# Two feed-forward passes and an attention pass on one core: feed-forward chunks placed between attention's steps

### What does this kernel compute?

```python
x = x + 0.5 * L0_ffn(layernorm(x))     # 16 experts of 64, top 4 by groups, one shared of 128
x = x + L0_attn(layernorm(x))          # 16 heads of 8, causal, S = 512
x = x + 0.5 * L0_ffn(layernorm(x))     # the same weights once more
x = x + 0.5 * L1_ffn(layernorm(x))     # 8 experts of 512, top 1, capacity 256
x = x + L1_attn(layernorm(x))          # gated linear recurrence along S
x = x + 0.5 * L1_ffn(layernorm(x))
# x: 4 batches x 512 tokens x 128, float32; L0_ffn is dense over its experts:
y = einsum("nei,ne,ehi->nh", silu(x @ Wg) * (x @ Wu), cw, Wd) + shared(x)
```

### Which lines change?

The first 18 chunks stay in f0, 38 go singly between attention's steps (the second half of the first pass, and 20 of the second), the last 16 stay in f1. Scores, gates and ups take turns in one ring of five banks; the activations' ring in attention has five buffers. Routers, norms and projections move to steps of their own. The zeros in attention's operands, three transfers before, are twelve copies by ScalarE in f0.

```diff
-        ring0 = [act[:, i, :] for i in range(3)] + [pair[:, S * i:S * i + S] for i in range(4)] + \
-                [xd[:, :, :].rearrange("p t r -> p (t r)")[:, S * i:S * i + S] for i in range(2)]
+        spare = [xd[:, :, :].rearrange("p t r -> p (t r)")[:, S * i:S * i + S] for i in range(2)]
+        act5 = [act[:, i, :] for i in range(3)] + spare
+        act9 = act5 + [pair[:, S * i:S * i + S] for i in range(4)]
...
-        SL = [ps[:, i, :] for i in range(6)]
+        SL = [ps[:, i, :] for i in range(5)]
...
+        FIRST, LAST = 2 * NK, 6 * NK + 2
...
+        PAIR_AT = (1, 6, 16, 24, 32, 41, 50, 60, 77, 90, 98, 106, 114, 122, 131, 139, 147, 156, 168, 176)
+        UP_AT = [u for a, z in zip(PAIR_AT, PAIR_AT[1:]) for u in (a, (a + z) // 2)]
+        W_AT = [("f0", 6), ("f0", 10), ("at", 8), ("at", 40), ("at", 85), ("at", 130), ("at", 165), ("f1", 10)]
...
+            ups_of[n] = (("f0", n) if n < FIRST else ("at", UP_AT[n - FIRST]) if n < LAST else
+                         ("f1", n - LAST + (n >= 7 * NK)))
...
+        for n in range(FIRST, LAST):
+            b, k = divmod(n, NK)
+            u = UP_AT[n - FIRST]
+            w = u + 2
+            if k and W_AT[b][0] == "at":
+                w = max(w, W_AT[b][1] + 6 + k)
+            place(weighs_at, n, "at", w)
+            d = max(UP_AT[n - FIRST + 1] if n + 1 < LAST else u + 8, w + 3) + (3 if k == 0 else 0)
+            place(downs_at, n, *(("f1", 1) if b == 6 else ("at", d)))
...
+        front("f0", ST_AT, 0, {14: "S", 15: "A", 16: "T", 17: "Q K", 18: "V"})
+        front("at", ST_F0, 2, {1: "R", 2: "r0", 3: "r1", 4: "r2", 5: "r3", 6: "r4", 8: "W"})
+        front("at", ST_F0, 3, {24: "S", 26: "A", 28: "T", 32: "R", 34: "r0", 35: "r1", 36: "r2", 37: "r3", 38: "r4", 40: "W"})
+        front("at", ST_F1, 0, {70: "S", 72: "A", 74: "T", 77: "R", 78: "r0", 79: "r1", 80: "r2", 81: "r3", 82: "r4", 85: "W"})
+        front("at", ST_F1, 1, {110: "S", 112: "A", 115: "T", 122: "R", 124: "r0", 125: "r1", 126: "r2", 127: "r3", 128: "r4",
+                               130: "W"})
...
+            u = UN * HG * b
+            front("at", ST_AT, b, {u - 20: "S", u - 18: "A", u - 17: "T", u - 15: "Q", u - 14: "K", u - 12: "V"})
...
+        front("f1", ST_AT, B - 1, {2: "FT", 4: "PO"})
+        front("f1", ST_F1, B - 1, {4: "S", 5: "A", 6: "T", 7: "R r0", 8: "r1 r2", 9: "r3 r4", 10: "W"})
+        front("f1", ST_M0, 2, {10: "S", 11: "A", 12: "T", 13: "R1", 14: "m1", 15: "C m2", 16: "m3"})
...
+                for n in ups_at.get((key, i), ()):
+                    slots.append(("gate", n))
+                    slots.append(("unit", n))
+                    plan_pe.append(("up", 0, n))
+                for n in downs_at.get((key, i), ()):
+                    plan_pe.append(("dn", 0, n))
...
-            sp.wait_ge(qrow_zero, 1)
-            nothing = qrow[0][:, :].bitcast(F32).unsqueeze(1).broadcast_to([P, 8, S])
-            for dst in (arena_f[:, 4096:8192], arena_r[:, 0:4096].bitcast(F32), arena_r[:, 4096:8192].bitcast(F32)):
-                sp.dma_start(dst.rearrange("p (n s) -> p n s", s=S), nothing).then_inc(arena_zero, 16)
...
-                sc.activation(sil[:, n % 2, :], GU[n % 2][:, 0, :], ACT.Silu).then_inc(silu_done, 1)
+                sc.activation(sil[:, n % 2, :], bank_of[("gate", n)], ACT.Silu).then_inc(silu_done, 1)
+
+            def zero(n):
+                if n == 0:
+                    sc.wait_ge(qrow_zero, 1)
+                dst = (arena_f[:, 4096:8192], arena_r[:, 0:4096], arena_r[:, 4096:8192])[n // 4]
+                c = slice(1024 * (n % 4), 1024 * (n % 4) + 1024)
+                sc.copy(dst[:, c].rearrange("p (n s) -> p n s", s=S),
+                        qrow[0][:, :].bitcast(F32).unsqueeze(1).broadcast_to([P, 2, S])).then_inc(arena_zero, 1)
...
+            def slot(op):
+                k = slots.index(op)
+                if k >= len(SL):
+                    name, n = slots[k - len(SL)]
+                    pe.wait_ge({"P1": max_done, "P2": exp_done, "gate": silu_done, "unit": mul_done}[name], n + 1)
+                return bank_of[op]
+
+            def up(_, n):
+                b, k = divmod(n, NK)
+                x = part[ST_F1 if b >= B else ST_F0, b % B]
                 for h in range(2):
+                    dst = slot(("unit" if h else "gate", n))
                     if k == 0:
                         o = W_SH + P * h
                     else:
                         o = 1024 * ((k - 1) // 4) + 512 * h + P * ((k - 1) % 4)
                     c = slice(o, o + P)
-                    ins = three(GU[n % 2][:, h, :], wuh[:, c], wul[:, c], xh[part[st, b]][:, :], xl[part[st, b]][:, :])
+                    ins = three(dst, wuh[:, c], wul[:, c], xh[x][:, :], xl[x][:, :])
                 ins.then_inc(up_done, 1)
```

More of the change, by code:

```diff
@@ L192, in build @@
         cwx_zero = sem("cwx_zero")
-        wt_done, wt_read, cw_out, cw_in = sem("wt_done"), sem("wt_read"), sem("cw_out"), [sem(f"cw_in{i}") for i in range(CW_BUFS)]
+        cw_out, cw_in = sem("cw_out"), [sem(f"cw_in{i}") for i in range(CW_BUFS)]
         routed, sig_done = sem("routed"), sem("sig_done")
@@ L229, in put @@
             side.setdefault((key, i), []).append(op)
[L231 to L272, removed]
@@ L274, in build, with front @@
-        for b in range(1, B):
-            front("f1", NK * (b - 1) + (b == 1), ST_F1, b, L0_FRONT)
-        for b in range(B - 1):
[L277 to L281, removed]
+        def front(key, st, b, steps):
+            for i, names in steps.items():
+                for name in names.split():
+                    put(key, i, name, st, b)
@@ new lines, in build, with place @@
+        PAIR_AT = (1, 6, 16, 24, 32, 41, 50, 60, 77, 90, 98, 106, 114, 122, 131, 139, 147, 156, 168, 176)
+        UP_AT = [u for a, z in zip(PAIR_AT, PAIR_AT[1:]) for u in (a, (a + z) // 2)]
+        W_AT = [("f0", 6), ("f0", 10), ("at", 8), ("at", 40), ("at", 85), ("at", 130), ("at", 165), ("f1", 10)]
+        ups_at, weighs_at, downs_at, ups_of = {}, {}, {}, {}
+        def place(table, n, key, i):
+            table.setdefault((key, i), []).append(n)
+        for n in range(8 * NK):
+            ups_of[n] = (("f0", n) if n < FIRST else ("at", UP_AT[n - FIRST]) if n < LAST else
+                         ("f1", n - LAST + (n >= 7 * NK)))
+            place(ups_at, n, *ups_of[n])
@@ new lines, in build @@
+        for i, ns in {0: (0,), 9: (1,), 10: (2, 3), 11: (4, 5), 12: (6, 7), 13: (8,), 14: (9, 10), 15: (11, 12), 16: (13, 14),
+                      17: (15, 16), 18: (17,)}.items():
+            for n in ns:
+                place(weighs_at, n, "f0", i)
+        for i, ns in {2: (0,), 10: (1, 2), 11: (3, 4), 12: (5, 6), 13: (7, 8), 15: (9, 10), 16: (11, 12), 17: (13, 14),
+                      18: (15, 16), 19: (17,)}.items():
+            for n in ns:
+                place(downs_at, n, "f0", i)
@@ new lines, in build @@
+        for n in range(FIRST, LAST):
[7 more added lines that the diff above has]
+            place(downs_at, n, *(("f1", 1) if b == 6 else ("at", d)))
+        for n in range(LAST, 7 * NK):
+            place(weighs_at, n, "f1", n - LAST + 1)
+            place(downs_at, n, "f1", n - LAST + 2)
@@ new lines, in build @@
+        for i, ns in {12: (63,), 14: (64, 65), 15: (66,), 16: (67, 68), 17: (69,), 18: (70,), 19: (71,)}.items():
+            for n in ns:
+                place(weighs_at, n, "f1", i)
+        for i, ns in {13: (63,), 15: (64, 65), 16: (66,), 17: (67, 68), 18: (69,), 19: (70,), 20: (71,)}.items():
+            for n in ns:
+                place(downs_at, n, "f1", i)
+        for b in range(8):
+            (key, i), = (s for s, ns in downs_at.items() if NK * b + NK - 1 in ns)
+            put(key, i, "Y", ST_F1 if b >= B else ST_F0, b % B)
@@ new lines, in build @@
+        front("at", ST_M0, 1, {172: "S", 173: "A", 175: "T", 177: "R1", 178: "m1"})
+        front("f1", ST_M0, 1, {0: "C m2", 1: "m3"})
+        for j in range(TB):
+            put("at", 147 + 2 * j, "D", ST_M0, j)
+            put("f1", 3 + j // 2, "D", ST_M0, TB + j)
+        for b in range(1, B):
+            u = UN * HG * b
+            front("at", ST_AT, b, {u - 20: "S", u - 18: "A", u - 17: "T", u - 15: "Q", u - 14: "K", u - 12: "V"})
+        for g in range(NG):
+            put("at", UN * g + UN + 2, "M", ST_AT, g)
+            if g < NG - 1:
+                put("at", UN * g + V_LAG + 12, "OT", ST_AT, g)
@@ new lines, in build @@
+        for b in range(B - 1):
+            u = UN * HG * b
+            front("at", ST_AT, b, {u + 65: "FT", u + 68: "PO"})
+        put("f1", 1, "OT", ST_AT, NG - 1)
+        front("f1", ST_AT, B - 1, {2: "FT", 4: "PO"})
+        front("f1", ST_F1, B - 1, {4: "S", 5: "A", 6: "T", 7: "R r0", 8: "r1 r2", 9: "r3 r4", 10: "W"})
+        front("f1", ST_M0, 2, {10: "S", 11: "A", 12: "T", 13: "R1", 14: "m1", 15: "C m2", 16: "m3"})
+        for j in range(TB):
+            put("f1", 17 + j // 2, "D", ST_M0, NT - 2 * TB + j)
```

(205 more changed lines are left out.)

63 lines of the change are left out of this document (17 added, 46 removed).

### What did one profiled run look like?

The page is one execution under the profiler, slowest core; times in us unless marked ns, Lnnn a source line. Parts: engine busy times, 40 slices in busy tenths (PEclk is TensorE's granted clock), DMA queues, the critical chain, the costliest instruction groups (busy, mean ns, idle before and its releaser), DMA issues. The chain is left out here.

```text
span 643.2 us, 9616 instructions
## 1 busy us (share of the span) xinstructions
PE 539.6 (84%) x3287; PEld 384.0 (60%) x3287; DVE 415.3 (65%) x1239; ACT 249.9 (39%) x439; POOL 218.9 (34%) x239
## 2 busy tenths in 40 slices
PE   5757998986997997899998989888988996676893
PEld 3636987764444443554544878777847954355593
DVE  5658776356775676778743786877555736585481
ACT  4233242221663554566566344442312305520130
POOL 2007444321221122212223443637450641227244
PEclk8888999986998999999999998889998999875998
DMA  8984133513331521522234240405012130111300
GB/s 288 379 209 132 37 132 101 177 30 121 101 98 40 153 61 48 167 64 68 77 123 176 120 150 3 140 26 155 12 43 71 39 91 1 33 34 47 79 27 30
DMA packets 45328, 62.46 MB, mean 97 GB/s; under 512 B 5890, under 2 KB 22816, under 8 KB 45024
## 3 DMA queue, kind: packets, MB, share of 16 engines
q1 hardware_dynamic: 43232, 58.02, 29.0%
q0 software_dynamic: 2048, 3.83, 1.8%
HBM read 40.77 MB, written 15.07 MB: 87 GB/s over the span
## 5 line engine op out<-in xcount | busy, mean ns | idle before, releaser
L886 DVE TENSOR_REDUCE tile_max<-ps 128x4 f32<-128x512 f32 x160 | 104.4, 685 | 34.2 <-PE ps L1258 18.2
L624 ACT ACTIVATE sil<-ps 128x512 f32<-128x512 f32 x72 | 43.0, 597 | 96.9 <-PE ps L1142 95.1
L633 ACT ACTIVATE arena_f<-ps 128x512 f32<-128x512 f32 x112 | 62.2, 598 | 40.2 <-PE ps L1271 39.7
L1271 PE MATMUL ps<-arena_r,krow 128*128 128x512 f32 x160 | 72.6, 463 | 0.5 <-ACT arena_f L633 0.4
L1255 PE MATMUL ps<-arena_r,qrow 128*128 128x512 f32 x160 | 71.2, 459 | 1.3 <-DVE xs L878 1.1
L1402 PE MATMUL ps<-maskb,identb 128*128 128x512 bf16 x247 | 61.4, 410 | 6.6 <-ACT mgb L599 5.2
L1140 PE MATMUL ps<-xh,wuh 128*128 128x512 f32 x144 | 65.4, 454 | 1.6 <-DVE act L873 1.5
L1215 PEld LDWEIGHTS ps<-wds,act 128*128 128x128 f32 x384 | 53.8, 206 | 12.1 <-POOL act L524 7.7
L1215 PE MATMUL ps<-wds,act 128*128 128x128 f32 x384 | 54.6, 291 | 7.1 <-POOL act L524 7.1
L1142 PE MATMUL ps<-xl,wuh 128*128 128x512 f32 x144 | 59.9, 416 | 0.0
L1141 PE MATMUL ps<-xh,wul 128*128 128x512 f32 x144 | 59.4, 412 | 0.0
(11 more groups left out here) (201 smaller groups left out, 1152.7 us busy)
## 6 DMA issues: line engine op xcount, KB each, us to landing
xf<-cw_rows SPq DMA_DIRECT2D x44, 256.0 KB, 3.6
cwb_own<-cw_rows SPq DMA_DIRECT2D x20, 256.0 KB, 3.7
arena_r<-qrow SPq DMA_DIRECT2D x2, 2048.0 KB, 17.7
arena_f<-in_w SPq DMA_DIRECT2D x2, 2048.0 KB, 10.0
qrow<-q_rows SPq DMA_DIRECT2D x16, 192.0 KB
arena_r<-k_rows SPq DMA_DIRECT2D x64, 48.0 KB
krow<-k_rows SPq DMA_DIRECT2D x16, 192.0 KB
arena_r<-q_rows SPq DMA_DIRECT2D x64, 48.0 KB
```

Of the source, the lines that this page charges most:

```text
L624: sc.activation(sil[:, n % 2, :], GU[n % 2][:, 0, :], ACT.Silu).then_inc(silu_done, 1)
L633: sc.activation(pt[k][:, :, P * (t - k):P * (t - k) + P], src, ACT.Exp, scale=DH ** -0.5).then_inc(exp_done, 1)
L886: v.tensor_reduce(tile_max[g % 2][:, t, k, :], src, X, ALU.max).then_inc(max_done, 1)
L1271: pe.matmul(dst, krow[g % 2][:, P * k:P * k + P], qz[g % 2][:, :, P * t:P * t + P], start=True, stop=True).then_inc(p2_done, 1)
```

### How fast was the old version?

| | us |
|---|---|
| time, median of 3 (lowest to highest) | 645.96 (644.63 to 649.04) |
| the profiled execution: its time; its span | 644.97; 643.2 |
| busy in the span: PE, PEld, DVE, ACT, POOL | 539.6, 384.0, 415.3, 249.9, 218.9 |
| one tile maximum (DVE), one exponential, one SiLU (ACT) | 0.685, 0.598, 0.597 |
| one weighing (POOL), one product of gate and up (DVE) | 1.307, 0.684 |

### What happened to the run time?

New time over old: 1.0909, so slower.

The changed kernel takes 705.38 us (median of 4, 705.11 to 706.23) where the kernel before took 646.68 (median of 4, 644.63 to 649.04): a ratio of 1.0909, interval 1.0868 to 1.0949. It is slower by 59 us; the forecast was 24 us faster.

A forecast was written before the change was run, and what follows sets the result against it. The prediction took the attention stretch to be bound by no single engine, with ScalarE fullest after the change. Its terms, -44 before attention, -56 behind it and +76 within it, sum to -24 us: 622 us, range 598 to 647.

The forecast's parts named there:

- attention's growth of 76 us: Attention stretch: chunks moved in, with lone SiLUs' table loads and one five-bank ring, lengthen it from 206 to about 282 us.
- ScalarE's tables: Attention stretch: two table loads of 1.28 us per lone SiLU, adding 38 x (0.6 + 2 x 1.28) = 120 us of ScalarE.
- the engine that would be fullest: Attention stretch: ScalarE, at about 254 us busy, becomes the fullest engine after the change.
- forecast 95: Before attention: 18 of 36 chunks remain, so the first tile maximum comes at about 95 us, 44 us earlier.
- forecast 56: Behind attention: 16 of 36 chunks and the last batch's router chain remain, so the 120 us shrink by about 56.
- the forecast of 282 us for the stretch: Attention stretch: predicted length after the change, up from 206 us by 76.
- forecast 254: Attention stretch: ScalarE's busy time rises from 113 to about 254 us, from 38 lone SiLUs and five routers.
- The strongest way to the other side: Attention stretch: five banks leave no slack across a 3.2 us lone SiLU with loads; 122 us added undiluted, ending at about 668.

### Why was the prediction wrong?

**The step that failed: attention's growth of 76 us.** The prediction took the attention stretch, in which TensorE was busy for 181.6 of 202 us, as bound by no single engine. It made its estimate from ScalarE's tables and five banks, named ScalarE as the engine that would be fullest, and let the stretch grow by 76 us. From the first tile maximum to the last exponential it grew by 159, from 204.4 to 363.8 us. The parts around it came out as forecast: the first maximum at 94.2 us (forecast 95), and 53.5 us less between attention and the experts' store (forecast 56). The measured parts, -45 + 159.4 - 53.5 + 0.4, make the +61 us by which the two spans differ.

**The main cause: the stretch that took the chunks had hardly any free TensorE time.** With the ten products of a chunk put alone between the attention steps of the kernel before, at the same 38 places and with nothing waiting for them, the time rose from 646.3 to 715.7 us. A group of ten steps with scores alone went from 10.2 to 12.5 us with one set of products and to 14.8 with two: the full 2.3 us each. TensorE from the first maximum to the last exponential:

| kernel | stretch, us | busy | without work | granted clock |
|---|---|---|---|---|
| before | 204.4 | 181.6 | 22.8 | 0.96 |
| before, ring of five, with the bare products | 274.3 | 260.4 | 13.9 | 1.00 |
| changed | 363.8 | 295.0 | 68.8 | 0.92 |

Of the 159 us, 113 are TensorE's busy time and 46 its time without work. The bare products lengthen the stretch by 64 us (210.7 us with the ring of five alone), before any other engine gets a chunk's work. A chunk moved out of the outer stages saved them about 2.6 us (98.5 us for 38, their routers and zeros included) and cost the stretch about 4.2 (159 for 38). The sum that was never made is 181.6 + 38 x 2.4 = 273 us for TensorE, without routers: the forecast of 282 us for the stretch left 9 us for all its waits.

The bare products alone would not have made the kernel slower: 64 us are less than the 98.5 saved, and less than the 76 allowed. The rest of the 159 us is what follows.

**The second cause, which the prediction did not see in the change: an order that flipped.** Before, the plan listed, at every tenth attention step, TensorE's transposition of the maxima (M) ahead of that of the outputs (OT); the new loops list OT first. Both use one PSUM bank, so M has to wait until VectorE has worked through what stands in its own list and has read OT's result. In the changed kernel TensorE's list at one such place looks like this (start and duration in us; L1335 is OT, L1286 is M, and the last three lines are products of a chunk's gate):

```profile
295.16 0.60 PE L1335 MATMUL ps<-cst,pair 128*128 128x128 f32 x4
300.34 0.33 PE L1286 MATMUL ps<-cst,mpad 128*128 128x128 f32 x1 [4.58 <-DVE pair L999]
300.43 0.62 PE L1197 MATMUL ps<-xh,wuh 128*128 128x512 f32 x1
300.84 0.63 PE L1198 MATMUL ps<-xh,wul 128*128 128x512 f32 x1
301.27 0.63 PE L1199 MATMUL ps<-xl,wuh 128*128 128x512 f32 x1
```

And three windows around it, in the columns of a window (the last but two is the granted clock):

```profile
290.00:296.00 6.00, 5.76 (x44) 3.63 (x43) 3.40 (x12) 4.64 (x7) 0.36 (x1) 1.00 0.35 109
296.00:300.00 4.00, 0.00 (x0) 0.00 (x0) 3.93 (x11) 0.00 (x0) 2.82 (x3) 1.00 0.01 2
300.00:305.00 5.00, 4.66 (x19) 3.77 (x20) 1.44 (x3) 3.31 (x4) 0.38 (x1) 0.66 0.44 131
```

TensorE stands still for 4.6 us while VectorE takes a norm and two maxima ahead of OT, and the products behind the wait start 0.42 us apart instead of 0.23, at a granted clock of 0.66. There are 14 waits of M for VectorE, 37.7 us in all. With only M put back ahead of OT the kernel took 681.4 us for 705.4: this order cost 24 us.

**ScalarE's tables: counted right, priced wrong.** The prediction expected two table loads of 1.28 us for each SiLU that stands alone among exponentials, 76 for 38; there are 68 in the stretch, and ScalarE is busy for 231 us (forecast 254). Yet with 63 of the loads gone (the gate copied instead of its SiLU taken) the changed kernel took 706.0 us, none less, and with M ahead of OT as well 676.4 for 681.4. The busy sum of ScalarE was not what ended the stretch. ScalarE's list at a lone SiLU in the changed kernel:

```profile
288.08 0.62 ACT L694 ACTIVATE arena_f<-ps 128x512 f32<-128x512 f32 x1
288.72 1.28 ACT L677 ACT_TABLE_LOAD   x1
290.01 0.60 ACT L677 ACTIVATE sil<-ps 128x512 f32<-128x512 f32 x1
290.63 1.28 ACT L694 ACT_TABLE_LOAD   x1
291.92 0.60 ACT L694 ACTIVATE arena_f<-ps 128x512 f32<-128x512 f32 x1
```

TensorE's list at the same place, the last three products of the chunk's up and the next score:

```profile
288.82 0.39 PE L1197 MATMUL ps<-xh,wuh 128*128 128x512 f32 x1
289.05 0.39 PE L1198 MATMUL ps<-xh,wul 128*128 128x512 f32 x1
289.28 0.39 PE L1199 MATMUL ps<-xl,wuh 128*128 128x512 f32 x1
...
290.31 0.47 PE L1310 MATMUL ps<-arena_r,krow 128*128 128x512 f32 x1
```

The first load begins while TensorE is still at the chunk's products, and the second runs while TensorE works on the next ones.

**The strongest way to the other side** was named as a ring of five banks without slack across a SiLU and its loads, ending at 668 us. The kernel did end on that side, but not by this mechanism: five banks for the scores alone took 646.3 us, as six did, and without the loads nothing was won. In the changed kernel TensorE's waits for a bank of the ring come to some 6 us of the 363.8; a longer ring with the chunks in it was not run.

**What stays open.** With M ahead of OT the stretch still takes 342 us, 138 more than before. The bare products account for 64, VectorE's routing for about 11 (without it the stretch takes 331.0), the loads for about 5. The last 60 us or so are not settled. The trace says only where they lie: beside the stretch with the bare products alone, TensorE is busy for 31 us more (291.6 for 260.4) and without work for 37 us more (50.7 for 13.9). In the busy part are the products of the moved routers and norms, and a granted clock of 0.95 for 1.00; a mean of 0.95 between its two levels, 1.2 and 2.4 GHz, is a tenth of the 342 us at the lower one, by estimate worth up to 17 us of work. The time without work is many short waits in lists that wait for each other in order (a score, its maximum, a SiLU, its product); the largest kind, OT's wait for ScalarE's copy of the maxima, makes 13.0 us. In this state TensorE's products are not the only bound: with 36 us of a chunk's products left out only 5.5 came off, at a lower granted clock.

### What carries over to other kernels?

Before work is moved into another stage, add up the busy time of the engine that does most of it there, from that stage's window: 182 us of 202 on TensorE had little room for 91 more, however idle the other three engines were. Such a sum is a first check and not the time: it gives 273 us, and the stretch took 274 with the bare products and 364 with all that came along. A cheap test of such room is the moved instructions alone, put between the others with nothing waiting for them, and read by the spacing of one regular instruction. Where a plan is rewritten, compare the order of everything that shares a bank: two lines that changed places cost 24 us.

### What was not expected of the hardware?

63 table loads of 1,283 ns, 81 us of ScalarE, could be taken out of a kernel of 705 us without a change of its time. In the list of ScalarE above the operations stand back to back around a load, 0.01 to 0.02 us apart, so that a change costs the load there and no more. The Trainium skill, "ScalarE: Activation LUTs", section "What ACT_TABLE_LOAD costs", gives 1283 ns for the load and some 1380 ns more for a drain at each change. The trace agrees on the load and shows no such drain.

With fewer products TensorE was granted less clock, and with more of them more. With one product of each three left in the chunks' gates and ups it was 0.92 for 0.96 over 309 us, and of 36 us of products left out TensorE's busy time gave back 18. With the bare products put into the kernel before it was 1.00 over the stretch, for 0.94 without them. At the full level, 2.4 GHz, products of 512 columns start 0.23 us apart in the lists above, and at the lower one, 1.2 GHz, 0.41 to 0.43. The Trainium skill, "TensorE: Matmul & The Clock Gate", section "Wait — 56ns, not 53.3ns?", gives 215.7 and 426.7 ns. The lower level agrees; at the full one these rows are some 15 ns longer.
